# Scatters of the first convolution's routed rows, chained one behind the other on the semaphore of the one in front

## The chip, the cores and the metric

The kernel runs on one core of one Trainium2 chip. The metric is device microseconds of one execution. Three executions of the kernel before gave a median of 2088.33 us (2087.74 to 2089.49).

## The reference, cut to what matters

A small network of two blocks works on 16 images of 128 channels and 32 x 32 pixels. Each block has a convolution and a mixture of experts over the 16384 pixels (tokens). In front of the first mixture, each token is normalised, scored against 8 experts, and sent to its best two:

```
x = x + conv_moe(layernorm_channels(x))        # block 0, convolution: stage A of the kernel
t = tokens(x)
n = layernorm(t)
p = softmax(n @ router_w.T);  top 2 experts of each token, weights w
t = t + sum over the two experts e of  w_e * W2_e (silu(W1_e n) * (W3_e n))   # stage B
...                                            # block 1: stages C, D, then the output F
```

## The kernel before, in words

One program runs all stages in order, with all waits written by hand as semaphores. Stage A takes one image per step; in each engine's loop a pass holds two steps. In the step numbered i, TensorE does the two chosen 3 x 3 convolutions of image i (`conv_half`, f16 halves in three products), the 1 x 1 convolution of image i+1 and the transposes and scores (`route_turn`, `logits`) of image i-1. VectorE works out the group norm, the choice of experts and, for image i-2, the slot of each token (`route_place`). ScalarE applies the activations and normalises rows (`route_rows`). GpSimd (POOL) has two jobs in stage A: it scatters the rows of image i-2 to the experts' regions of `slot_rows` in DRAM (`scatters`, L618), and then adds the activated 1 x 1 convolution of image i+1 to its image (L653, semaphore `A_acc0`).

A scatter is an indirect DMA of 128 rows of 132 floats (528 bytes). An image has 8 groups of 128 tokens, and each token goes to two experts, so there are 16 scatters in each image: 8 out of row buffer 0, then 8 out of row buffer 1. Row buffer 1 is a copy of row buffer 0 with another expert's weight in it. Each scatter adds 16 to the semaphore of its row buffer, `A_scattered_rows0` or `A_scattered_rows1`, when its rows have landed.

There is one set of two row buffers for all images, so the buffers are written again once in each step, and the writers wait for the scatters of the image in front:

- ScalarE's `route_rows` (L1043) writes buffer 0 of the next image after it has waited for all of `A_scattered_rows0`. Behind it in ScalarE's order stand the activation of the first convolution (L1074) and all that follows.
- ScalarE's copy of buffer 0 into buffer 1 (L1118), the last instruction of ScalarE's step, waits for all of `A_scattered_rows1`. VectorE's `route_place` waits for that copy (`A_rows2_ready`) before L1498, and from there goes to the slot numbers (L1564, semaphore `A_slots_known`), for which the scatters of that image wait.

At the end of stage A, the scatters of image 14 and image 15 stand outside the loop. The FFN of stage B starts with four early tiles, and SyncE loads its fifth tile (L496) after all scatters of stage A have landed. POOL issues image 15's scatters between the first tiles' small copies and the first scatter of FFN rows (L639).

The call that is changed:

```
for k in range(choices):
    for tt in range(TPI):
        pool_e.indirect_dma_start(...).then_inc(sem(f"{p}scattered_rows{row_buffer(p, i, k)}"), 16)
```

`scatters` also serves stage C with p = "C_" and one choice. `apart(engine)` adds one to a semaphore on which nobody waits, so that a wait stands in an instruction of its own.

Of the kernel before, what the change touches and what calls it, by code (L numbers as in the profile page):

```python
# [43 lines left out]
TPI = PIX // P  # L44
# [85 lines left out]
def live(i, n):  # L130

    return not isinstance(i.b, int) or 0 <= i.b < n
# [31 lines left out]
def build(nc, a, out):  # L164
# [6 lines left out]
    with ctx:  # L171
# [5 lines left out]
        def apart(eng):  # L177


            eng.sem_inc(sem("passed_waits"), 1)  # L180

        def sem(name):
            if name not in sems:
                sems[name] = ctx.enter_context(nc.semaphore(name))
            return sems[name]
# [121 lines left out]
        def row_buffer(p, i, k):  # L307

            return k if p == "A_" else i.u
# [253 lines left out]
        def _(pool_e):  # L563
# [41 lines left out]
            def scatters(p, i, choices):  # L605

                if not live(i, IMAGES):
                    return
                pool_e.wait_ge(sem(p + "slots_known"), i.b + 1)
                apart(pool_e)  # L610
                if isinstance(i.b, int) and i.b == IMAGES - 2:
                    for k in range(2):
                        pool_e.wait_ge(sem(f"{p}scattered_rows{k}"), 16 * TPI * (IMAGES - 2) * choices // 2)
                        apart(pool_e)
                    pool_e.sem_inc(sem("early_rows"), 1)
                for k in range(choices):
                    for tt in range(TPI):
                        pool_e.indirect_dma_start(  # L618
                            slots, bass.IndirectOffsetOnAxis(ap=slot_i[:, row_buffer(p, i, k), tt:tt + 1], axis=0),
                            rows[row_buffer(p, i, k)][:, tt, :], None, bounds_check=SLOTS - 1, oob_is_err=False  # L620
                        ).then_inc(sem(f"{p}scattered_rows{row_buffer(p, i, k)}"), 16)

            def tile_step(p, i, n, dst, limit):
                if live(i, n):
# [20 lines left out]
            def a_step(i):  # L645
                scatters("A_", i + (-2), 2)
                nxt = i + 1
                if live(nxt, IMAGES):

                    pool_e.wait_ge(sem("A_silu0"), nxt.b + 1)  # L650
                    if some(nxt.b - 1):
                        pool_e.wait_ge(sem("A_tok_done"), nxt.b - 1)
                    pool_e.tensor_tensor(acc[nxt.u], act_o[of(0)], xcm[nxt.u], ALU.add).then_inc(sem("A_acc0"), 1)  # L653
# [21 lines left out]
            def c_step(i):  # L675
                nxt = i + 1
                if isinstance(i.b, int) and i.b == -1:
                    for k in range(3):
                        sum_rows(Img(k // 2, k % 2))
                elif live(i + 3, IMAGES):  # L680
                    sum_rows(i + 3)
                if live(nxt, IMAGES):

                    pool_e.wait_ge(sem("C_low"), nxt.b + 1)
                    apart(pool_e)
                    v = vpad[nxt.u]
                    pool_e.tensor_copy(v[:, :, 0, 1:W + 1], v[:, :, 2, 1:W + 1]).then_inc(sem("C_border_done"), 1)
                    pool_e.tensor_copy(v[:, :, H + 1, 1:W + 1], v[:, :, H - 1, 1:W + 1]).then_inc(sem("C_border_done"), 1)
                    pool_e.wait_ge(sem("C_border_done"), nxt.b * 4 + 2)
                    apart(pool_e)  # L690
                    pool_e.tensor_copy(v[:, :, :, 0], v[:, :, :, 2]).then_inc(sem("C_border_done"), 1)
                    pool_e.tensor_copy(v[:, :, :, W + 1], v[:, :, :, W - 1]).then_inc(sem("C_border_done"), 1)
                scatters("C_", i + (-2), 1)
# [1378 lines left out]
```

## Time and profile before

| what | value |
|---|---|
| median of three executions | 2088.33 us (2087.74 to 2089.49) |
| the profiled execution: span, first to last instruction | 2373.5 us |
| the profiled execution's own time, other than its span | not given |
| mean granted TensorE clock in the profile | 0.879 of full speed |
| busy share of the span: PE, DVE, ACT, POOL | 74%, 64%, 43%, 44% |
| scatters of rows on L618 (256 in stage A, 128 in stage C) | 384, mean 1010 ns |

The profile is one execution, recorded by the hardware profiler. The span runs from the first to the last instruction. The time of the profiled execution is known by its span alone, which is 285.2 us above the median of the executions that were timed. A row of the timeline has the start, the duration, the engine, the line of the kernel, the operation, what it writes and reads, and in brackets how long the engine was idle before it and what ended that idle time. For a DMA_INDIRECT on POOL the duration is the time that POOL works on it; the landing of the rows has no row of its own. "remote" as a releaser stands for a semaphore event that the profile puts down to no engine of the core. "issue" is time in which the engine waited for nothing that the profile shows.

### The profile page before, as it was taken

The page shows a single profiled execution, that of the slowest core. Times are in us where ns is not written, and L with a number is a line of the kernel's source. Part 1 is how long each engine was busy: PE and PEld are TensorE (multiplying, and loading weights), DVE is VectorE, ACT ScalarE, POOL GpSimd, SP SyncE. Part 2 cuts the span into 40 slices and gives each one's busy share as a digit, 9 for nine tenths or more (in the row PEclk, how much of TensorE's full clock was granted, in tenths as well). Part 3 has the DMA queues.
Part 4 walks back from the last instruction along what each step waited for, and adds up shares of the span by engine and source line. Part 5 has one row for each costly group of instructions (what it writes and reads, how often), then busy time and mean ns, then how long its engine had stood idle before and what let it go on. Part 6 is the DMA issues. An engine that isn't in the chain of part 4 may idle for free.

```text
span 2373.5 us, 40208 instructions
## 1 busy us (share of the span) xinstructions
PE 1745.3 (74%) x8924; PEld 941.9 (40%) x8925; DVE 1521.7 (64%) x5423; ACT 1020.1 (43%) x1718; POOL 1040.3 (44%) x1196
## 2 busy tenths in 40 slices
PE   0387777776667775699999999287877868899822
PEld 0333333333333432354445445154544444444312
DVE  1856555545455554577777777476766647788678
ACT  0433333333233332476666667135455524555411
POOL 0003333333333334576566666525455344666600
PEclk9889888878888887799999999599899979999955
DMA  9300001001000002322222221412211013222044
GB/s 267 102 19 28 28 28 36 28 31 33 33 31 28 27 19 59 87 81 74 71 73 79 74 72 46 106 40 60 72 56 45 18 40 95 72 81 72 19 133 151
DMA packets 180085, 149.22 MB, mean 63 GB/s; under 512 B 19302, under 2 KB 161822, under 8 KB 179960
## 3 DMA queue, kind: packets, MB, share of 16 engines
q1 hardware_dynamic: 153336, 98.05, 14.9%
q0 software_dynamic: 26624, 49.93, 6.2%
q14 instruction: 99, 0.81, 0.1%
q8 instruction: 26, 0.43, 0.1%
HBM read 76.00 MB, written 77.34 MB: 65 GB/s over the span
## 4 chain that ended last, share of the span: by engine, by line
PE 38%; DVE 22%; issue 13%; another core or an unknown queue 11%; ACT 7%; POOL 5%; SPq 2%; DMA 1%; ACTq 1%; DVEq 1%; POOLq 0%
PE banks L734 10%; PE banks L736 9%; PE banks L735 9%; PE banks L729 6%; ACT work L1043 3%; POOL slot_rows L618 2%; SPq L429 2%; DVE small L1896 1%; PE banks L747 1%; PE banks L946 1%; DVE small L1392 1%; DVE small L1247 1%; POOL tokens L673 1%; POOL tokens L670 1%
## 5 line engine op out<-in xcount | busy, mean ns | idle before, releaser
L639 POOL DMA_INDIRECT ffn_rows<-work x448 | 471.0, 1051 | 293.9 <-issue 182.1
L618 POOL DMA_INDIRECT slot_rows<-work,small x384 | 387.8, 1010 | 325.5 <-issue 153.3
L729 PE MATMUL banks<-small,work 128*128 128x128 f32 x1472 | 239.9, 308 | 300.8 <-ACT work L1043 118.2
L729 PEld LDWEIGHTS banks<-small,work 128*128 128x128 f32 x1472 | 193.9, 158 | 379.4 <-issue 170.7
L1784 DVE TENSOR_TENSOR work<-work 128x512 f16<-128x512 f32 x376 | 261.4, 695 | 12.8
L734 PE MATMUL banks<-work,wb_h 128*128 128x512 f16 x648 | 247.7, 382 | 26.6 <-DVE work L1800 9.7
L735 PE MATMUL banks<-work,wb_h 128*128 128x512 f16 x648 | 247.0, 381 | 0.0
L736 PE MATMUL banks<-work,wb_l 128*128 128x512 f16 x648 | 246.9, 381 | 0.0
L734 PE MATMUL banks<-work,wa_h 128*128 128x512 f16 x576 | 243.4, 423 | 3.6 <-ACT work L1074 3.3
L735 PE MATMUL banks<-work,wa_h 128*128 128x512 f16 x576 | 243.1, 422 | 0.0
L736 PE MATMUL banks<-work,wa_l 128*128 128x512 f16 x576 | 241.9, 420 | 0.0
L1800 DVE SCALAR_TENSOR_TENSOR work<-banks,small,work 128x512 f32<-128x512 f32 x216 | 160.5, 748 | 112.2 <-ACT work L1150 79.8
L1043 ACT ACTIVATE work<-tokens,small 128x128 f32 (+1 forms) x384 | 152.7, 481 | 124.7 <-DVE small L1913 104.3
L1150 ACT ACTIVATE work<-banks,small 128x512 f32<-128x512 f32 x216 | 148.0, 686 | 106.2 <-PE banks L736 80.5
L653 POOL TENSOR_TENSOR work<-work 128x1024 f32<-128x1024 f32 x16 | 37.6, 2351 | 337.5 <-ACT work L1074 337.5
L1172 ACT ACTIVATE work<-work 128x512 f16<-128x512 f32 x216 | 135.0, 625 | 44.4 <-DVE work L1800 38.7
L1156 ACT ACTIVATE work<-banks,small 128x512 f32<-128x512 f32 x160 | 105.5, 686 | 66.0 <-remote 32.9
L1074 ACT ACTIVATE work<-banks,small 128x1024 f32<-128x1024 f32 x48 | 57.9, 1205 | 170.4 <-DVE small L1611 170.2
L734 PE MATMUL banks<-work,wd_h 128*128 128x512 f16 x320 | 123.6, 386 | 9.3 <-issue 5.8
L735 PE MATMUL banks<-work,wd_h 128*128 128x512 f16 x320 | 123.3, 385 | 0.0
L736 PE MATMUL banks<-work,wd_l 128*128 128x512 f16 x320 | 123.3, 385 | 0.0
L946 PE MATMUL banks<-work,wb_l 128*128 128x512 f16 x432 | 112.9, 405 | 4.8 <-DVE wb_l L1887 4.8
(307 smaller groups left out, 3110.6 us busy)
## 6 DMA issues: line engine op xcount, KB each, us to landing
wa_l<-slot_rows SPq DMA_DIRECT2D x112, 264.0 KB
work<-ffn_rows SPq DMA_DIRECT2D x48, 512.0 KB, 5.2
ffn_rows<-small SPq DMA_DIRECT2D x32, 256.0 KB, 3.7
work<-in_x SPq DMA_DIRECT2D x16, 512.0 KB, 3.3
out_image<-work SPq DMA_DIRECT2D x16, 512.0 KB, 2.6
ffn_rows<-work POOLq DMA_INDIRECT x448
slot_rows<-work,small POOLq DMA_INDIRECT x384
slot_rows<-small SPq DMA_DIRECT2D x17, 264.0 KB, 4.1
```

The source lines that it names most:

```text
L618: pool_e.indirect_dma_start(slots, bass.IndirectOffsetOnAxis(ap=slot_i[:, row_buffer(p, i, k), tt:tt + 1], axis=0), rows[row_buffer(p, i, ...
L639: pool_e.indirect_dma_start(dst, bass.IndirectOffsetOnAxis(ap=idg[old.v][:, qq, 0:1].bitcast(I32), axis=0), yt[old.u][:, qq, :], None, bou ...
L729: last = pe.transpose(dst[:, tt * P:(tt + 1) * P], x, ident)
L734: pe.matmul(dst, wh, nh, start=start, stop=False)
L735: pe.matmul(dst, wh, nl, start=False, stop=False)
L736: return pe.matmul(dst, wl, nh, start=False, stop=stop)
L946: last = pe.matmul(pair[i.u][:, half * 512:(half + 1) * 512], diag[i.u][:, w, k, :], vpad[i.u][:, v, h0 + dy:h0 + dy + H // 2, dx:dx + W], ...
L1043: last = act.activation(dst(tt), src(tt), ACT.Identity, scale=s.rstd[:, tt:tt + 1], bias=s.bias[:, tt:tt + 1])
L1150: act.activation(sg[m], psum[:, 2 + 2 * m, :], ACT.Silu, scale=scale[:, S1:S1 + 1]).then_inc(sem(p + "silu"), 1)
L1172: act.activation(gh[i.u][:, j, :], g32[j], ACT.Copy).then_inc(sem(p + "gh_done"), 1)
L1784: dve.tensor_tensor(gl[i.u][:, j, :], g32[j], gh[i.u][:, j, :], ALU.subtract).then_inc(sem(p + "gl_done"), 1)
L1800: dve.scalar_tensor_tensor(out=g32[j], in0=psum[:, 3 + 2 * m, :], scalar=scale[:, NS + S1:NS + S1 + 1], in1=sg[m], op0=ALU.mult, op1=ALU.m ...
```

## The change

In stage A alone, each scatter but the first out of a row buffer waits until the one in front of it has landed. The count waited for is 128 for each image in front (8 scatters of 16) and 16 for each scatter in front in this image. The first scatter out of buffer 1 does not wait for the last one out of buffer 0. That makes 14 waits in each image. Stage C's scatters, the order of the scatters, their data and all other waits stay as they are. In the changed file all lines behind `scatters` stand four lines further down (L618 becomes L622).

```
                 for k in range(choices):
+                    landed = sem(f"{p}scattered_rows{row_buffer(p, i, k)}")
                     for tt in range(TPI):
+                        if tt and p == "A_":
+                            pool_e.wait_ge(landed, i.b * (16 * TPI) + 16 * tt)
+                            apart(pool_e)
                         pool_e.indirect_dma_start(
                             slots, bass.IndirectOffsetOnAxis(ap=slot_i[:, row_buffer(p, i, k), tt:tt + 1], axis=0),
                             rows[row_buffer(p, i, k)][:, tt, :], None, bounds_check=SLOTS - 1, oob_is_err=False
-                        ).then_inc(sem(f"{p}scattered_rows{row_buffer(p, i, k)}"), 16)
+                        ).then_inc(landed, 16)
```

## Rows read from the trace of the kernel before

**Rows 1.** The page: its first line

```profile
span 2373.5 us, 40208 instructions
```

**Rows 2.** Busy time by stretch: a step without scatters, then thirteen steps with them

```profile
core 0: us, PE busy (x) PEld busy (x) DVE busy (x) ACT busy (x) POOL busy (x), PEclk, DMA share, GB/s
...
165.97:200.53 34.56, 31.81 (x168) 16.42 (x168) 25.94 (x148) 16.00 (x29) 2.34 (x1) 1.00 0.05 16
200.53:883.09 682.56, 488.55 (x2353) 246.43 (x2351) 367.28 (x2210) 220.63 (x378) 243.32 (x221) 0.84 0.09 30
```

**Rows 3.** Timeline of POOL, one step of stage A: first and last of 16 scatters

```profile
514.65 2.35 POOL L653 TENSOR_TENSOR work<-work 128x1024 f32<-128x1024 f32 x1 [19.58 <-ACT work L1074]
528.49 1.80 POOL L618 DMA_INDIRECT slot_rows<-work,small  x1 [11.48 <-DVE small L1564]
...
548.48 0.97 POOL L618 DMA_INDIRECT slot_rows<-work,small  x1 [0.31 <-issue]
569.08 2.36 POOL L653 TENSOR_TENSOR work<-work 128x1024 f32<-128x1024 f32 x1 [19.63 <-ACT work L1074]
```

**Rows 4.** Timeline of ACT in the same step: router activation, route_rows, copy to buffer 1

```profile
551.83 0.25 ACT L1100 ACTIVATE small<-banks,small 8x1 f32<-8x1 f32 x1 [13.07 <-remote]
552.07 3.18 ACT L1043 ACTIVATE work<-tokens,small 128x128 f32 x8
...
568.89 1.05 ACT L1118 ACTIVATE work<-work 128x1024 f32<-128x1024 f32 x1
```

**Rows 5.** Timeline of PE in the same step: the router product, and the next wait

```profile
538.81 0.20 PE L834 MATMUL banks<-small 128*8 128x1 f32 x2 [1.35 <-issue]
...
552.23 0.56 PE L777 MATMUL banks<-small 128*128 128x2 f32 x2 [11.78 <-ACT small L1100]
```

**Rows 6.** Who waited for whom from 200 to 890 us: total, times, longest

```profile
ACT small L1100 <- remote: 132.2, 13, 13.1
...
ACT work L1096 <- remote: 82.6, 12, 9.9
```

**Rows 7.** Timelines of POOL, ACT and SP: three scatters and who waited for their landing

```profile
902.11 0.97 POOL L618 DMA_INDIRECT slot_rows<-work,small  x1 [0.31 <-issue]
...
904.51 3.19 ACT L1043 ACTIVATE work<-tokens,small 128x128 f32<-128x128 f32 x8 [8.94 <-DMA slot_rows<-work,small]
...
944.25 0.97 POOL L618 DMA_INDIRECT slot_rows<-work,small  x1 [0.30 <-issue]
...
947.05 3.18 ACT L1043 ACTIVATE work<-tokens,small 128x128 f32<-128x128 f32 x8 [9.90 <-DMA slot_rows<-work,small]
...
1498.60 0.97 POOL L639 DMA_INDIRECT ffn_rows<-work  x1 [0.30 <-issue]
...
1500.81 16.98 SPq L527 DMA_DIRECT2D work<-ffn_rows  x8
```

**Rows 8.** Timelines of DVE, POOL and SP: slots worked out, and an ordinary wake of SP

```profile
524.66 0.24 DVE L1498 TENSOR_SCALAR work<-small 128x8 f32<-128x8 f32 x2
...
527.43 0.17 DVE L1564 CAST small<-small 128x16 int32<-128x16 f32 x1
...
135.21 2.35 POOL L653 TENSOR_TENSOR work<-work 128x1024 f32<-128x1024 f32 x1 [24.35 <-ACT work L1074]
...
137.74 0.35 SPq L479 DMA_DIRECT2D work<-in_x  x1
```

**Rows 9.** Timelines of POOL and SP, end of stage A: images 13, 14, 15, fifth tile

```profile
892.35 1.79 POOL L618 DMA_INDIRECT slot_rows<-work,small  x1 [6.91 <-DVE small L1564]
...
933.32 1.50 POOL L618 DMA_INDIRECT slot_rows<-work,small  x1 [20.00 <-issue]
...
965.81 0.98 POOL L618 DMA_INDIRECT slot_rows<-work,small  x1 [9.79 <-DVE small L1564]
...
985.49 0.97 POOL L618 DMA_INDIRECT slot_rows<-work,small  x1 [0.31 <-issue]
...
997.24 6.72 SPq L496 DMA_DIRECT2D wa_l<-slot_rows  x4
```

## The prediction

> **What bounds the kernel now.** The busy time by stretch comes first, since the change touches stage A alone. Thirteen steps of stage A take 682.56 us, 52.5 us each, with PE busy for 488.55 us of it; the step just in front, with the same routing work but no scatter in flight yet, takes 34.56 us with PE busy for 31.81 us [rows 2]. So while scatters run a step is 18 us longer, and PE no longer bounds it.
>
> The timelines of one step show where the 18 us go. POOL issues 16 scatters from 528.49 to 549.45 us and then idles 19.63 us for the next addition [rows 3]. Meanwhile PE has done the router product at 538.81 us, but ACT's L1100, which waits for it, starts only at 551.83 us, after 13.07 us that the profile calls remote. PE then waits 11.78 us for L1100 [rows 5]. That start is 2.4 us behind the end of the last scatter on POOL [rows 3, 4]. The list of waits has this 13 times on L1100 (132.2 us) and 12 times on L1096 (82.6 us) [rows 6]: 214.8 us, or 16.5 us for each of the thirteen steps. Something holds ACT while scatters are outstanding, and no row says what.
>
> The span is 2373.5 us [rows 1], 285.2 us above the median of 2088.33 us. Of the 285.2 us, 214.8 would go if this stall belonged to the profiled execution alone. I take it so: in a timed run a step of stage A is about 34.6 us. (If all 285.2 us lay in the thirteen steps, it would be 52.5 - 21.9 = 30.6 us.) This choice carries the forecast; the rivals drop it.
>
> **The change, part by part.** Per image POOL gets 14 waits, each with one semaphore count behind it. As instructions they cost next to nothing; the price is that a scatter starts only when the one in front has landed.
>
> *One link of the chain.* POOL works 0.97 us on a scatter [rows 7]. Today the next begins 0.30 us later, a pitch of 1.27 us. In the chain there follow the landing and POOL's restart. For the landing: SP's first load behind the last FFN scatter starts 1.24 us after that scatter's end (1499.57 to 1500.81) [rows 7]; of this about 0.18 us is SP's own start, as between POOL's addition ending at 137.56 and SP's load at 137.74 [rows 8]. That leaves 1.06 us. For the restart: VectorE's L1564 ends at 527.60 us and POOL's scatter, which waited for it, starts at 528.49 [rows 3, 8], 0.89 us. A link is then 0.97 + 1.06 + 0.89 = 2.92 us. Low end: the whole 2.21 us from the FFN scatter's start to SP's load, with no restart of POOL beyond what is in it. High end: ACT's second wait, 944.25 to 947.05, 2.80 us [rows 7], plus the whole 0.89, 3.69 us. I take 2.92, because SP's wait has least in it besides the landing, and the restart is measured on this very instruction.
>
> The Trainium skill, "DMA: Bandwidth & Descriptors", section "Anatomy of one DMA — SWDGE (gpsimd) path", puts such a DMA at about 2.0 us plus bytes over 436 GB/s, most of it the write receipt that has to arrive before the semaphore moves. For 67.6 KB that makes an estimate of 2.16 us a link, and the page's rule speaks against the change, since a chain pays the fixed part every time. By 2.16 us the sum below would be +68 us instead of +239; the trace agrees on building and landing (2.03 us) but adds the restart.
>
> *What waits behind the chain.* On POOL itself the addition stands behind the scatters, and its idle time of 19.63 us [rows 3] gives cover; its result is used only when the next image's first convolution is done. The tighter reader is the reuse of the row buffers. From an image's first scatter to the next image's first scatter there runs a closed loop: first scatter's extra 0.83 us (1.80 against 0.97), 1.27 us between the two buffers' first links, 14 links, building and landing of the last (2.03), ACT's copy into buffer 1 (1.05) [rows 4], VectorE from L1498 to the end of L1564 (2.94) [rows 8], POOL's restart (0.89). Everything but the links is 9.0 us.
>
> Before: 0.83 + 15 x 1.27 + 2.03 + 1.05 + 2.94 + 0.89 = 26.8 us, under the step of 34.6, so today the loop is hidden with 7.8 us to spare. After: 9.0 + 14 x 2.92 = 49.9 us (39.9 to 60.7 by the ends). The cover is gone and the loop becomes the step. ACT's copy stands last in its step, so ACT waits there; VectorE then waits at L1498 with the group norm of the second convolution woven around it, and through these PE waits.
>
> Buffer 0 is second. Its eight rows have landed 0.83 + 7 x 2.92 + 2.03 = 23.3 us after the first scatter; in the profile route_rows starts at +23.6 us, and the copy 16.8 us behind it [rows 3, 4]: 40.1 us, earlier than buffer 1's landing at 45.0. So buffer 1 decides.
>
> *The sum.* Thirteen steps: 13 x (49.9 - 34.6) = +198.9 us. End of stage A: images 13 to 14 take 40.97 us, 14 to 15 take 32.49, and image 15's scatters 20.65 to the end of the last [rows 9], 94.1 us. After: 49.9 + 49.9 + 44.0 = 143.8, so +49.7 us. The last landing would be at 987.5 us and the fifth tile's load goes at 997.24 [rows 9], so 9.7 us are covered there; +40.0 us remain. Stage C, B, D and F: nothing, their instructions and waits stay; B only starts later. Total +239 us: 2327 us.
>
> Against the profiled execution's own span the same loop gives another answer: 13 x (49.9 - 52.5) + 40 = +6 us if the stall shrinks with spaced scatters. That is why the two must be kept apart.
>
> For the range: with 2.21 us a link the loop is 39.9 us and the total is 13 x 5.3 + 10 = +79 us (2167; the end of stage A is then 39.9 + 39.9 + 34.0 - 94.1 - 9.7 = +10). With 3.69 us it is 13 x 26.1 + (60.7 + 60.7 + 54.7 - 94.1 - 9.7 = 72) = +411 us (2499).
>
> **The rivals.**
> 1. *The stall is real in timed runs, and back-to-back scatters cause it.* Then spacing them lets ACT's L1100 through between two landings, and a step falls from 52.5 us to the loop. For it: L1100 always starts just behind the last scatter [rows 3, 4], and the step without scatters is 18 us shorter [rows 2]. Against: the 285.2 us between span and median then have no place. At 2.92 us the time is 2088 + 6 = 2094, no real change. At the low link it is 13 x (39.9 - 52.5) + 10 = -154 us, 1934: faster. The change of sign comes at about 2.88 us a link.
> 2. *The stall is real and lasts until the last landing, however the scatters are spaced.* L1100 then starts 0.83 + 1.27 + 40.9 + 0.97 + 2.4 = 46.4 us after the first scatter instead of 23.3: 13 x 23.1 + 40 = +340 us, 2428. For it: the constant 2.4 us. Against: as in 1.
> 3. *The waits are met at once*, if landings were under 0.3 us: no change, 2088. All three landings seen [rows 7] speak against it.
>
> **How the numbers follow.** Forecast (stall in the profile only, loop binds) 0.74, rival 2 0.11, rival 1 0.13 (0.08 faster, 0.05 the same), rival 3 0.02. A measurement of this kernel can tell about 0.2%, 4 us, from no change. That makes slower 0.85, the same 0.07, faster 0.08. The likeliest case gives 2327 us. Its ends are 2167 and 2499; the profile's step may also be off by some us in both directions (30.6 or 38). The range 2130 to 2450 holds rival 2, all of the forecast's case but 0.05 of it at the high end, and leaves out rivals 1 and 3.
>
> **What the profile after would show.** Scatters of stage A some 2.9 us apart (right between 2.2 and 3.7), and POOL waiting on DMA in front of 14 of 16. ACT's L1118 idle before it, released by the DMA of slot_rows, and POOL's addition coming late by itself without anybody waiting. If L1100 still starts only behind the last scatter, rival 2 holds; if its wait is short, the stall came from scatters standing close together. If a link is under 2.5 us, the size is wrong; if the median drops, the choice of 34.6 us was.

## The result, and the profile after

The changed kernel takes 2388.47 us (median of four executions, 2382.95 to 2388.70), against 2088.03 us for the kernel before beside it (2085.08 to 2089.49). The ratio is 1.1436, with a 95% interval of 1.1417 to 1.1456: slower, by 300 us. The forecast was 2327 us, +239. The profiled execution's own time is 2382.95 us, its span 2381.2 us. Lines of the changed file behind `scatters` stand four further down.

The page of the changed kernel: first line, the chain that ended last by engine, the scatters (part 5: busy, mean ns of one, idle time before and what ended most of it), route_rows, and the time from a scatter's issue to its landing (part 6).

```profile
span 2381.2 us, 40516 instructions
...
PE 43%; DMA 18%; DVE 16%; issue 12%; ACT 6%; SPq 2%; ACTq 1%; POOL 1%; POOLq 1%; DVEq 0%
...
L622 POOL DMA_INDIRECT slot_rows<-work,small x384 | 390.0, 1016 | 681.5 <-DMA slot_rows<-work,small 498.8
...
L1047 ACT ACTIVATE work<-tokens,small 128x128 f32 (+1 forms) x384 | 152.7, 481 | 357.5 <-DMA slot_rows<-work,small 252.4
...
slot_rows<-work,small POOLq DMA_INDIRECT x384, 2.3
```

POOL now waits 498.8 us for landings, and 18% of the chain that ended last is DMA (2% in the kernel before, as measured again in the first experiment). The timeline of POOL, one step of stage A, answers to [rows 3]:

```profile
551.47 1.79 POOL L622 DMA_INDIRECT slot_rows<-work,small  x1 [5.20 <-DVE small L1568]
...
555.45 0.97 POOL L622 DMA_INDIRECT slot_rows<-work,small  x1 [2.19 <-DMA slot_rows<-work,small]
...
558.60 0.97 POOL L622 DMA_INDIRECT slot_rows<-work,small  x1 [2.18 <-DMA slot_rows<-work,small]
...
575.75 0.97 POOL L622 DMA_INDIRECT slot_rows<-work,small  x1 [0.30 <-issue]
...
598.73 0.97 POOL L622 DMA_INDIRECT slot_rows<-work,small  x1 [2.19 <-DMA slot_rows<-work,small]
599.71 2.36 POOL L657 TENSOR_TENSOR work<-work 128x1024 f32<-128x1024 f32 x1
606.39 1.72 POOL L622 DMA_INDIRECT slot_rows<-work,small  x1 [4.32 <-DVE small L1568]
```

Two scatters in a chain stand 3.15 us apart (555.45 to 558.60): 0.97 us of work and 2.18 us in which POOL waits for the landing and starts again. The first scatter out of buffer 1 (575.75) follows without a wait, as the change says. The next image's first scatter comes 54.92 us after this image's. A pass of the loop holds two steps, and they differ: those of images 2, 4 and 6 take 54.3 to 55.4 us, those of images 1, 3, 5 and 7 take 56.2 to 59.9. The step shown is image 6's.

The timeline of ACT in the same step answers to [rows 4]: router activation, route_rows, copy into buffer 1.

```profile
562.25 0.25 ACT L1104 ACTIVATE small<-banks,small 8x1 f32<-8x1 f32 x1 [0.99 <-PE banks L838]
...
576.87 3.18 ACT L1047 ACTIVATE work<-tokens,small 128x128 f32 x8 [14.37 <-DMA slot_rows<-work,small]
...
601.04 1.06 ACT L1122 ACTIVATE work<-work 128x1024 f32<-128x1024 f32 x1 [8.59 <-DMA slot_rows<-work,small]
```

ACT now waits twice in a step: 14.37 us for buffer 0 and 8.59 us for buffer 1. The router activation, which stood 13.07 us behind a "remote" releaser in [rows 4], waits 0.99 us for PE. The list of waits from 200 to 890 us, which answers to [rows 6], has no "remote" row:

```profile
POOL slot_rows L622 <- DMA slot_rows<-work,small: 372.2, 166, 3.4
PE banks L733 <- ACT work L1047: 195.3, 23, 17.0
ACT work L1047 <- DMA slot_rows<-work,small: 190.7, 12, 18.7
...
ACT work L1122 <- DMA slot_rows<-work,small: 105.7, 12, 10.1
```

PE's 195.3 us are the same wait passed on: its transposes (L733) need the rows that route_rows writes. On POOL 372.2 us in 166 waits are 2.24 us each; with 0.97 us of work the mean link is 3.21 us.

### The profile page after: what moved, and what is told of

Same layout as the page of the kernel before. It is cut to its first block, busy times and chain, and to the rows that moved or that the text cites. A ratio compares the mean times of both kernels' runs of the same rounds, so it can differ in the third digit from the quotient of the medians.

```text
span 2381.2 us, 40516 instructions
## 1 busy us (share of the span) xinstructions
PE 1702.3 (71%) x8924; PEld 936.0 (39%) x8925; DVE 1526.2 (64%) x5423; ACT 1014.3 (43%) x1718; POOL 1055.8 (44%) x1196
## 4 chain that ended last, share of the span: by engine, by line
PE 43%; DMA 18%; DVE 16%; issue 12%; ACT 6%; SPq 2%; ACTq 1%; POOL 1%; POOLq 1%; DVEq 0%
DMA slot_rows<-work,small 17%; PE banks L738 10%; PE banks L740 9%; PE banks L739 9%; PE banks L733 8%; PE banks L950 4%; ACT work L1047 3%; SPq L429 2%; ACT work L1140 1%; PE banks L960 1%; DVE small L1371 1%; DVE small L1251 1%; DVE small L1396 1%; PE banks L751 1%; DVE work L2046 1%
## 5 line engine op out<-in xcount | busy, mean ns | idle before, releaser
L622 POOL DMA_INDIRECT slot_rows<-work,small x384 | 390.0, 1016 | 681.5 <-DMA slot_rows<-work,small 498.8
L643 POOL DMA_INDIRECT ffn_rows<-work x448 | 485.5, 1084 | 235.7 <-issue 164.2
L733 PE MATMUL banks<-small,work 128*128 128x128 f32 x1472 | 241.6, 309 | 468.6 <-ACT work L1047 341.3
L733 PEld LDWEIGHTS banks<-small,work 128*128 128x128 f32 x1472 | 195.0, 159 | 547.2 <-issue 368.7
L738 PE MATMUL banks<-work,wb_h 128*128 128x512 f16 x648 | 247.8, 382 | 6.1 <-issue 4.5
L739 PE MATMUL banks<-work,wb_h 128*128 128x512 f16 x648 | 247.7, 382 | 0.0
L740 PE MATMUL banks<-work,wb_l 128*128 128x512 f16 x648 | 247.4, 382 | 0.0
L738 PE MATMUL banks<-work,wa_h 128*128 128x512 f16 x576 | 234.1, 406 | 3.5 <-ACT work L1078 3.2
L739 PE MATMUL banks<-work,wa_h 128*128 128x512 f16 x576 | 232.0, 403 | 0.0
L740 PE MATMUL banks<-work,wa_l 128*128 128x512 f16 x576 | 231.0, 401 | 0.0
L1625 DVE SCALAR_TENSOR_TENSOR work<-work,small 128x1024 f32<-128x1024 f32 x32 | 41.1, 1285 | 209.1 <-ACT work L1078 209.1
L950 PE MATMUL banks<-work,wb_l 128*128 128x512 f16 x432 | 107.6, 391 | 4.8 <-DVE wb_l L1891 4.8
L950 PE MATMUL banks<-work,wb_h 128*128 128x512 f16 x432 | 106.2, 387 | 1.6 <-DVE wb_h L1891 1.6
```

The costliest lines, as they stand in the source:

```text
L622: pool_e.indirect_dma_start(slots, bass.IndirectOffsetOnAxis(ap=slot_i[:, row_buffer(p, i, k), tt:tt + 1], axis=0), rows[row_buffer(p, i, ...
L643: pool_e.indirect_dma_start(dst, bass.IndirectOffsetOnAxis(ap=idg[old.v][:, qq, 0:1].bitcast(I32), axis=0), yt[old.u][:, qq, :], None, bou ...
L733: last = pe.transpose(dst[:, tt * P:(tt + 1) * P], x, ident)
L738: pe.matmul(dst, wh, nh, start=start, stop=False)
L739: pe.matmul(dst, wh, nl, start=False, stop=False)
L740: return pe.matmul(dst, wl, nh, start=False, stop=stop)
```

## The experiments

**The kernel before, measured again.** No edit. The question is whether the "remote" stall of [rows 4 to 6] belongs to timed executions.

> The kernel before, unchanged, recorded once more. Theory 1 (ACT's long waits in stage A belonged to that one recorded execution): a recorded execution whose own time is about 2088 has a span of about 2087, no remote waits on the router activation of stage A, and a step of 33 to 37 us between the first scatters of two images. Theory 2 (the stall is there in every execution): the span is again about 2373 with a step of 52 us, or the step of 52 us stands in a span of 2088 and the 285 us are missing elsewhere.

Measured: 2089.22 us (2087.11 to 2090.17, eight executions), ratio 1.0004 [0.9993, 1.0014]. The step, 38.70 us in the mean of thirteen, lies above the 33 to 37 us that were expected; the rest goes with theory 1. Its profiled execution has the span of a timed one. The page's first line:

```profile
span 2087.6 us, 40208 instructions
```

And rows of its timelines of POOL, then ACT:

```profile
488.08 1.72 POOL L618 DMA_INDIRECT slot_rows<-work,small  x1 [10.22 <-DVE small L1564]
...
499.00 0.97 POOL L618 DMA_INDIRECT slot_rows<-work,small  x1 [0.30 <-issue]
...
529.00 1.78 POOL L618 DMA_INDIRECT slot_rows<-work,small  x1 [11.53 <-DVE small L1564]
...
497.13 0.25 ACT L1100 ACTIVATE small<-banks,small 8x1 f32<-8x1 f32 x1 [0.99 <-PE banks L834]
501.43 3.18 ACT L1043 ACTIVATE work<-tokens,small 128x128 f32 x8 [4.05 <-DMA slot_rows<-work,small]
```

L1100 waits 0.99 us for PE, and nothing is "remote": the 285 us of stall belonged to the one execution recorded in [rows 1 to 9]. This profile is the one that the changed kernel has to be compared with. It also shows what [rows 4] hid: ACT's route_rows waits, already here, for buffer 0, whose eighth scatter ended at 499.97; the landing is seen 1.46 us later. That is so in nine of the thirteen steps; in the other four VectorE's row statistics (L1409) end the wait. From the start of route_rows to the next image's first scatter it is 27.57 us in this step.

**One buffer chained, then the other.** Two kernels, each with seven of the fourteen waits; the second has `k == 1`.

```
-                        if tt and p == "A_":
+                        if tt and p == "A_" and k == 0:
```

> Only the scatters out of buffer 0 are chained: 7 waits per image, half of the change. Theory 1 (the loop through the row buffers): the eight rows of buffer 0 land 25.5 us after the first scatter, route_rows waits for them, and the copy comes 15.6 us behind route_rows, so the loop is about 46 us, 11 us over a step of 35: about 2250 us (2220 to 2280). Theory 3 (what counts is POOL's time per image): half the waits cost half of the change, 2238 us, the same as chaining buffer 1 alone.

> Only the scatters out of buffer 1 are chained: 7 waits per image. Theory 1: buffer 0 has landed after 12 us and holds nobody; buffer 1 has landed 36 us after the first scatter, the loop is about 41 us, 6 us over a step of 35: about 2180 us (2150 to 2200), clearly under the run with buffer 0 chained. Theory 3: 2238 us, the same as with buffer 0 chained.

Measured: 2309.26 us with buffer 0 chained, ratio 1.1061 [1.1043, 1.1080], and 2165.51 us with buffer 1 chained, 1.0361 [1.0344, 1.0379]. The same seven waits cost 221 us in one buffer and 77 us in the other (each against the kernel before timed beside it, 2087.8 to 2089.0 us in all rounds), so neither the count of waits nor POOL's longer work sets the price. Buffer 0 costs 59 us more than expected, and more than the range that was given. Its kernel's timelines of POOL, ACT and DVE:

```profile
476.44 1.72 POOL L622 DMA_INDIRECT slot_rows<-work,small  x1 [8.56 <-DVE small L1568]
...
530.78 1.80 POOL L622 DMA_INDIRECT slot_rows<-work,small  x1 [11.54 <-DVE small L1568]
...
501.68 3.18 ACT L1047 ACTIVATE work<-tokens,small 128x128 f32 x8 [15.93 <-DMA slot_rows<-work,small]
...
516.62 1.05 ACT L1122 ACTIVATE work<-work 128x1024 f32<-128x1024 f32 x1
...
526.95 0.24 DVE L1502 TENSOR_SCALAR work<-small 128x8 f32<-128x8 f32 x2
```

Buffer 0 lands 25.24 us after the first scatter, and 29.10 us more pass to the next image's. The copy into buffer 1 (516.62) waits for nothing and is over at 517.67, but VectorE's L1502 starts only at 526.95: row statistics, a group norm and the second choice of experts stand between. In the kernel with buffer 1 chained it is the copy that waits, and in the step shown the next first scatter follows 4.90 us behind its start:

```profile
505.92 1.06 ACT L1122 ACTIVATE work<-work 128x1024 f32<-128x1024 f32 x1 [10.18 <-DMA slot_rows<-work,small]
...
510.82 1.72 POOL L622 DMA_INDIRECT slot_rows<-work,small  x1 [3.85 <-DVE small L1568]
```

**One wait for each buffer.**

```
-                        if tt and p == "A_":
+                        if tt == 4 and p == "A_":
```

> One wait in the middle of each buffer's eight scatters instead of seven: the fifth waits for the first four. Theory 1: the loop is about 31 us and stays under a step of 35, so 2088 us within 0.5%. Theory 2 (a real stall, caused by scatters standing close): the pauses let ACT through, under 2060 us. Theory 3: 2 of 14 waits, +43 us, 2131 us.

Measured: 2116.15 us, ratio 1.0139 [1.0122, 1.0156]. The expectation of no change was wrong: a single link more in each buffer, about 1.9 us (3.21 in place of 1.27), already moves the time by 27.5 us. route_rows starts 1.72 us later behind the first scatter, and the step is 1.59 us longer (table below). Buffer 0's loop has next to no slack.

**Both chains at once, buffer 0 later without a chain.** If the landing of buffer 0 is what counts, chains that run side by side must cost as much as buffer 0's alone, and putting buffer 0 behind buffer 1 must cost time with no wait added.

```
-                for k in range(choices):
+                for tt in range(TPI):
...
-                    for tt in range(TPI):
+                    for k in range(choices):
```

> The scatters of the two row buffers take turns (buffer 0, buffer 1, buffer 0, ...), each still waiting for the landing of the one in front of it out of its own buffer: the same 14 waits, but both chains run at once. Theory A (the loop through buffer 0 is the step: the landing of buffer 0, then about 27.6 us from ACT's route_rows to the next image's first scatter, measured in the kernel before as 501.43 to 529.00): buffer 0 lands about 0.83 + 7 x 3.2 + 2.1 = 25 us after the first scatter, so a step stays near 53 us, and the time is 2280 to 2320 us, as with buffer 0 chained alone (2309). Theory B (as predicted: buffer 1's landing decides): it lands at +27 us, and 27 + 7 = 34 us is under the step, so the time is 2088 to 2110 us.

The second edit is made in the kernel before:

```
-                for k in range(choices):
+                for k in reversed(range(choices)):
```

> The kernel before, without any chain, with the scatters of buffer 1 issued before those of buffer 0 in the first convolution. Theory A (buffer 0's loop): buffer 0 lands 0.83 + 15 x 1.27 + 1.5 = 21.4 us after the first scatter in place of about 13, so a step goes from 39.2 to about 48 to 50 us: 2089 + 13 x 9 to 11 = 2205 to 2240 us, with no wait added at all. Theory B (only the last landing of all counts, whichever buffer it is): no change, 2085 to 2095 us.

Measured: 2306.06 us, ratio 1.1040 [1.1023, 1.1057], for the side-by-side chains, and 2248.04 us, 1.0761 [1.0744, 1.0777], for the swapped order. Both go with theory A, the swapped order 8 us above its range. The timeline of POOL and one row of ACT with the chains side by side:

```profile
481.25 1.72 POOL L622 DMA_INDIRECT slot_rows<-work,small  x1 [8.56 <-DVE small L1568]
...
485.15 0.97 POOL L622 DMA_INDIRECT slot_rows<-work,small  x1 [0.90 <-DMA slot_rows<-work,small]
486.44 0.97 POOL L622 DMA_INDIRECT slot_rows<-work,small  x1 [0.31 <-issue]
488.29 0.97 POOL L622 DMA_INDIRECT slot_rows<-work,small  x1 [0.89 <-DMA slot_rows<-work,small]
...
506.54 3.19 ACT L1047 ACTIVATE work<-tokens,small 128x128 f32 x8 [15.97 <-DMA slot_rows<-work,small]
```

A chain's link stays 3.14 us (485.15 to 488.29) although POOL puts a scatter of the other buffer between: a link is latency, and POOL's own work hides in it. In the swapped kernel POOL issues at its old pitch and never waits for a landing; ACT waits instead:

```profile
461.98 1.72 POOL L618 DMA_INDIRECT slot_rows<-work,small  x1 [8.55 <-DVE small L1564]
...
481.91 0.97 POOL L618 DMA_INDIRECT slot_rows<-work,small  x1 [0.30 <-issue]
...
513.80 1.80 POOL L618 DMA_INDIRECT slot_rows<-work,small  x1 [11.55 <-DVE small L1564]
...
484.33 3.19 ACT L1043 ACTIVATE work<-tokens,small 128x128 f32 x8 [11.36 <-DMA slot_rows<-work,small]
```

**Buffer 0 released in pairs.** A version that might beat both: route_rows waits for each pair of scatters just before it overwrites their rows.

```
-                        ).then_inc(sem(f"{p}scattered_rows{row_buffer(p, i, k)}"), 16)
+                        ).then_inc(sem(f"A_scattered_row0_{tt // (TPI // 4)}" if p == "A_" and k == 0 else f"{p}scattered_rows{row_buffer(p, i, k)}"), 16)
...
+                    if some(earlier) and p == "A_":
+                        act.wait_ge(sem(f"A_scattered_row0_{tt // (TPI // 4)}"), earlier * 16 * (TPI // 4))
+                        apart(act)
+                    return rows[buf][:, tt, 0:C]
```

The waits of SyncE and POOL for all of buffer 0 are changed to match.

> The kernel before, with four semaphores in place of one for the scatters of buffer 0, two scatters each: route_rows writes its first groups of 128 tokens as soon as the scatters of these groups have landed, and waits for the last two only with its last two. Theory A (buffer 0's loop is the step already in the kernel before, since route_rows waits 3.7 us for its landing): six of the eight activations, 2.4 us, move ahead of the wait, a step goes from 39.2 to about 36.8 us, and the time is 2050 to 2070 us. Theory B (another limit sets the 39.2 us, and the wait of route_rows is slack): 2084 to 2094 us.

Measured: 2077.75 us (2075.73 to 2079.19), ratio 0.9951 [0.9937, 0.9964]: 0.5% faster than the kernel before, between the ranges of the two theories. The step is unchanged (39.45 us against 39.62). The wait for the landing is gone; in all thirteen steps VectorE's row statistics (L1424) now end ACT's wait.

```profile
498.04 3.18 ACT L1052 ACTIVATE work<-tokens,small 128x128 f32 x8 [2.22 <-DVE small L1424]
```

route_rows starts 0.54 us earlier behind the first scatter, and what follows it takes 0.36 us longer (table below). The gain lies at the end of stage A, where the fifth tile's load comes at 798.89 in place of 809.16 us. So in the kernel before buffer 0's loop stands level with another limit: lengthening it costs at once, shortening it gains nothing within the loop. What the other limit is, no run shows.

**The end of stage A by itself.**

```
-                        if tt and p == "A_":
+                        if tt and p == "A_" and isinstance(i.b, int):
```

> The chain in images 14 and 15 alone (the two whose scatters stand outside the loop); images 0 to 13 as in the kernel before. It takes the end of stage A apart from the thirteen steps. In the changed kernel the first early tile is loaded 243.9 us later than in the kernel before measured again (1000.16 against 756.28) and the fifth tile 296.0 us later (1105.13 against 809.16), which leaves 52 us for the end. If the two parts add up, the time is 2089 + 52 = 2141 us (2130 to 2150). By the forecast's own term for the end, +40 us: 2129 us. If the end is only late because the loop left it late, 2088 to 2100 us.

Measured: 2178.42 us, ratio 1.0423 [1.0407, 1.0439], outside all three expectations. The edit did more than it was meant to: images 12 and 13 stand outside the loop too, so it chained four images. The next edit adds `and i.b >= IMAGES - 2`.

> The chain in images 14 and 15 alone. In the run before, the steps of images 12 and 13 stood outside the loop as well, so four images were chained there: its first early tile was loaded 39.6 us later than in the kernel before (795.87 against 756.28) and its fifth 93.3 us later (902.46 against 809.16), so 53.7 us lay behind the first early tile. If the end of stage A is worth that by itself, wherever the images in front stand: 2089 + 54 = 2143 us (2135 to 2150). If only a loop that is late makes the end late, 2088 to 2110 us.

Measured: 2137.57 us, ratio 1.0238 [1.0221, 1.0255], +48.7 us. SyncE's timeline, first the kernel before measured again, then this kernel, then the changed kernel; the first row of each is the early tiles' load, the second the fifth tile's, which waits for all scatters:

```profile
756.28 4.19 SPq L496 DMA_DIRECT2D wa_l<-slot_rows  x4
809.16 437.97 SPq L496 DMA_DIRECT2D wa_l<-slot_rows  x68
```

```profile
753.86 4.19 SPq L496 DMA_DIRECT2D wa_l<-slot_rows  x4
859.14 438.22 SPq L496 DMA_DIRECT2D wa_l<-slot_rows  x68
```

```profile
1000.16 4.40 SPq L496 DMA_DIRECT2D wa_l<-slot_rows  x4
1105.13 437.89 SPq L496 DMA_DIRECT2D wa_l<-slot_rows  x68
```

Between the two loads lie 52.9, 105.3 and 105.0 us. The end costs 52 us whether or not the images in front are chained, and the rest of the 300 us lies in front of it.

**A window in place of a chain.** In the kernel before, a scatter out of buffer 0 waits for the fourth in front of it, on four semaphores taken in turn (`A_scattered_row0_0` to `_3`), which route_rows then all waits for.

```
+                        if tt >= 4 and p == "A_" and k == 0:
+                            pool_e.wait_ge(sem(f"A_scattered_row0_{tt % 4}"), i.b * 32 + 16)
+                            apart(pool_e)
```

The counts on these semaphores and the waits of SyncE, POOL and ACT for all of buffer 0 are changed to match.

> The kernel before, in which a scatter out of buffer 0 in the first convolution waits for the landing of the fourth one in front of it (four semaphores, taken in turn, in place of one; route_rows waits for all four): 4 waits in each image, but four scatters under way. If only the latency counts, the scatter waited for started 4 x 1.27 = 5.1 us earlier and has landed after 2.3 us of it, so every wait is met and the time stays at 2084 to 2094 us. If a wait costs POOL its restart of 0.9 us even when met, buffer 0 lands 3.6 us later, a step is 3 us longer, and the time is 2120 to 2140 us.

Measured: 2088.02 us, ratio 0.9995 [0.9986, 1.0004]: no change. Four waits that are met as they are reached cost nothing that this measurement can tell; the pitch stays 1.27 us. So the price of the chain is not the wait as an instruction, but the time until a landing that has not come yet, and the restart behind it.

The runs together. All columns but the time are means over seven steps, from image 1's first scatter to image 8's, in each kernel's own timelines of POOL and ACT. The second column is ACT's start on route_rows behind the step's first scatter, the third what is left from there to the next image's first scatter.

| kernel | step | first scatter to route_rows | from there to the next first scatter | time |
|---|---|---|---|---|
| before, again | 39.62 us | 12.52 us | 27.10 us | 2089.22 us |
| buffer 0 in pairs | 39.45 us | 11.98 us | 27.46 us | 2077.75 us |
| one wait each | 41.21 us | 14.24 us | 26.98 us | 2116.15 us |
| buffer 1 chained | 42.83 us | 13.07 us | 29.76 us | 2165.51 us |
| buffer 1 first, no chain | 50.51 us | 22.56 us | 27.96 us | 2248.04 us |
| buffer 0 chained | 53.55 us | 25.76 us | 27.79 us | 2309.26 us |
| chains side by side | 53.63 us | 25.67 us | 27.95 us | 2306.06 us |
| the change | 56.45 us | 25.86 us | 30.59 us | 2388.47 us |

Whatever makes buffer 0 late lengthens the second column. Buffer 1's chain lengthens the third, by 2.7 us alone and by 2.8 us on top of buffer 0's. The copy's wait for buffer 1 is one reason. Another is POOL's addition, which stands behind the last scatter and now runs beside VectorE's choice of experts. Rows of POOL and DVE in the changed kernel, then of the same DVE instruction with buffer 0 alone chained:

```profile
319.64 2.37 POOL L657 TENSOR_TENSOR work<-work 128x1024 f32<-128x1024 f32 x1
...
319.55 2.55 DVE L1485 SCALAR_TENSOR_TENSOR small<-small 128x64 f32<-128x64 f32 x1
...
312.42 0.20 DVE L1485 SCALAR_TENSOR_TENSOR small<-small 128x64 f32<-128x64 f32 x1
```

L1485 lasts 2.55 us in place of 0.20 and ends 0.09 us behind the addition. From its start to the next first scatter it is then 9.14 us (319.55 to 328.69) in place of 6.78 (312.42 to 319.20). The copy is over at 322.03; without the 2.35 us VectorE would be at L1502 at about 322.49, an estimate from the 2.94 us between the two instructions with buffer 0 chained (312.42 to 315.36). So in this step the addition, and not buffer 1's landing, costs the last 2.35 us. In 11 of the thirteen steps of the changed kernel one VectorE instruction lasts 2.1 to 3.1 us until the addition's end; in the kernel before, measured again, none that the addition overlaps in these steps lasts over 0.7 us. In the steps of images 2, 4 and 6 the copy and the addition end within 0.03 us of each other, and no run takes the two apart. Nor does a run move the addition away from the scatters: that it holds VectorE is read from the traces alone.

## Why the prediction was right, and where it was off

The sign and the range held, and so did the kind of mechanism: a closed loop through the row buffers sets the step. Which buffer decides was wrong (point 5), POOL's addition was taken as free (point 7), and the total was as near as it was because errors cancelled (point 6). Point by point:

1. *The stall in the recorded execution is no part of a timed run.* Right: the kernel before, measured again, has a span of 2087.6 us and no "remote" wait. Rival 1 (the stall is real, and spacing the scatters shortens it) and rival 2 (it lasts until the last landing) fall with it. Rival 3 (waits met at once) falls by 166 waits of 2.24 us, though the window of four shows what it would have looked like.

2. *"In a timed run a step of stage A is about 34.6 us."* Too low. From image 0's first scatter to image 13's it is (717.17 - 214.05) / 13 = 38.70 us in the kernel before measured again. The step taken as the model had no scatter in flight, so the wait of route_rows for buffer 0 was not in it; but with that wait gone (buffer 0 in pairs) thirteen steps still take 38.73 us each, so that wait alone is not the reason. Nor was it "the same routing work": VectorE has 148 instructions in the model step [rows 2] and 168 a step here, PE 168 and 180. What makes the 4.1 us is open.

3. *One link, 2.92 us.* Measured 3.21 us, inside the bounds of 2.21 and 3.69. The landing is 2.3 us after the issue on the page, in place of 0.97 + 1.06 = 2.03; the rest, 0.9 us, is what the forecast had for POOL's restart (0.89). The Trainium skill, "DMA: Bandwidth & Descriptors", section "Anatomy of one DMA — SWDGE (gpsimd) path", puts one such DMA at about 2.0 us plus its bytes over 436 GB/s. The estimate of 2.16 us from these figures is near the 2.3 us of one landing, but a link of two dependent DMAs on one engine takes the restart as well. By 2.16 us the sum was +68 us; the chip shows +300.

4. *Buffer 1's loop, 49.9 us.* The mechanism is right: copy, VectorE and the next first scatter stand in the row order forecast, and ACT waits at the copy. In the step shown it is 47.26 (551.47 to 598.73, first to last scatter) + 2.31 (to the copy's start) + 1.06 + 4.29 (to the next first scatter) = 54.92 us. The forecast had 42.98 + 2.03 + 1.05 + 3.83. The links make 4.3 us of the 5.0 us that were missing. Over thirteen steps it is (941.10 - 215.39) / 13 = 55.82 us, since in every second step VectorE, held by POOL's addition, is later than the copy (point 7).

5. *"Buffer 0 is second", at 40.1 against 45.0 us.* This step failed. It ended buffer 0's loop at the copy, with VectorE's 2.94 us behind it, as if the copy were always the last to arrive. When the copy is early, L1502 waits for VectorE's own order: 9.28 us (517.67 to 526.95) in the kernel with buffer 0 chained. Buffer 0's loop is therefore 25.76 + 27.79 = 53.55 us in the mean, where the forecast had 40.1 us to the copy's start and so, by its own terms, 45.0 us to the next first scatter (40.1 + 1.05 + 2.94 + 0.89). Chained alone, it gives 53.55 of the change's 56.45 us; chaining buffer 1 as well adds the last 2.9, not all of it by its landing (point 7). This also kept the forecast from seeing that the kernel before had no slack there: it allowed 7.8 us, but room exists for buffer 1 alone. There it is about 10 us, an estimate: with buffer 1 chained the last scatter starts 13.6 us later, and the step is 3.2 us longer.

6. *The sum.* Thirteen steps were +198.9 us, and are 13 x (55.82 - 38.70) = +222.6. The step before came out 4.1 us higher than taken, the loop 5.9 us, so two errors of 53 and 77 us mostly cancelled; that is luck. The end of stage A was +40 us. From image 13's first scatter to the fifth tile's load it is 1105.13 - 941.10 = 164.0 us against 809.16 - 717.17 = 92.0, +72.0: three loops of about 55 in place of 50, and image 15's last landing with no cover left (1101.44 to 1105.13). Of the 32 us that the term lacked, 12.9 lie in the kernel before, whose 92.0 us are 104.9 in the recorded execution that the forecast was read from (892.35 to 997.24) [rows 9]. With 1.3 us in front of image 0 these are 295.9 us, the delay of the fifth tile's load (1105.13 - 809.16 = 296.0); stage C then starts 295.9 us later (1585.17 against 1289.28), so stage B gives nothing back.

7. *"POOL's addition coming late by itself without anybody waiting."* This step failed in part. L657 follows the last scatter at 599.71, and the list of waits from 200 to 890 us has no wait for it. But it was put at nothing, and it now falls on VectorE's way to the slot numbers: there a VectorE instruction lasts until the addition's end, 2.55 us in place of 0.20 in the rows below the table. In the steps of images 1, 3, 5 and 7 this, and not the copy, is part of the way from route_rows to the next first scatter: 31.60 us in their mean, against 29.10 with buffer 0 alone chained.

What stays open: what else holds the kernel before at 38.7 us a step, level with buffer 0's loop, and how the 2.8 us that buffer 1's chain adds divide between its landing and the addition in the steps where both end together. Of a link's 0.9 us no run here measures how much is the semaphore count that stands between the wait and the scatter.

## What to carry to other kernels

A chain of dependent DMAs costs its latency once a link, start to landing plus the issuing engine's restart (here 3.21 us against a pitch of 1.27), while waits that look four transfers back cost nothing here. Price it at the reader that needs the buffer first, and follow that reader's loop to the end through the order of every engine behind it: here the same seven waits cost 221 us in one buffer and 77 us in the other. Ask of every instruction that the waits push back what it will run beside, even if nobody waits for it. When a profile's span is far from the timed median, take another profile before a step's length is read from it.

## What was not expected of the hardware

One recorded execution of the kernel before was 285 us longer than the timed ones, with ACT waiting up to 13.1 us at a time for a semaphore event that the profile puts down to no engine of the core [rows 6]; none of the other profiles shows such a wait, and its cause is open.

TensorE's granted clock fell where PE waited. The busy time of the engines over the thirteen steps, first before (measured again), then after (PE, PEld, DVE, ACT, POOL busy, granted clock, DMA share, GB/s):

```profile
214.05:717.17 503.12, 444.18 (x2341) 229.88 (x2342) 361.27 (x2183) 217.58 (x376) 248.26 (x222) 0.96 0.12 40
```

```profile
215.39:941.10 725.71, 469.55 (x2345) 244.84 (x2345) 388.55 (x2183) 218.58 (x376) 246.23 (x222) 0.84 0.08 28
```

For the same 13 images PE is busy 34.2 us a step at a mean of 0.96 of the 2.4 GHz level and 36.1 us at 0.84. The chain of waits thus made PE's own work 6% longer, and a part of that stands in the loop. PE's transposes behind route_rows, in the step shown of the kernel before (measured again) and in that with buffer 0 chained:

```profile
504.76 1.06 PE L729 MATMUL banks<-small,work 128*128 128x128 f32 x8 [2.39 <-ACT work L1043]
...
505.01 1.94 PE L733 MATMUL banks<-small,work 128*128 128x128 f32 x8 [14.26 <-ACT work L1047]
```

In the first PE had waited 2.39 us, and the granted clock is 1.00, the 2.4 GHz level. In the second it had waited 14.26 us; the granted clock is 0.99 from 490 to 495 us and 0.50, the 1.2 GHz level, from 495 to 508.5 us. The eight transposes take 1.94 us in place of 1.06, and the four products of 128x512 behind them 0.63 us each in place of 0.39. The next route_rows starts 28.54 us behind this one in place of 27.00, and from route_rows to the next first scatter it is 29.10 us in place of 27.57: about 1.5 us of the loop. In the steps of image 4 of the two kernels the same loss is made up before the next first scatter (26.10 against 26.16 us).
